# The sum x + h formed once beside the first layer norm, in place of three GpSimd additions a turn

## What was changed

The three GpSimd additions a turn (`base`) and the loads of x for them are gone. In their place GpSimd adds h to x once for each half of the rows, in place, in two additions of 128 x 2048 elements, as soon as the half's layer norm is complete; ScalarE's queue stores both halves to a DRAM scratch in step 1 of turn 0 and, in step 5, waits until both stores have landed. From turn 1 on, ScalarE's queue loads the base one row block (32 KB) at a time, in steps 5 and 7 of the turn before and 1 and 3 of the turn itself; the last addition of `add_sum` reads it there. Turn 0 reads it from SBUF. Since `x_all` now has to live longer, the squares of the second half go to a part of `words` that is not yet filled.

```diff
+        base_dram = nc.dram_tensor("base_rows", [T, P, D], F32, kind="Internal").ap()
...
-        x_sup, x1_sup = super_rows(79 * KB), super_rows(80 * KB)
+        base_sup, x1_sup = super_rows(79 * KB), super_rows(80 * KB)
...
-        sq_all = [early[:, 4 * HD:5 * HD].rearrange("p (t d) -> p t d", t=HALF), x_all[:, 0]]
+        sq_all = [early[:, 4 * HD:5 * HD].rearrange("p (t d) -> p t d", t=HALF),
+                  words[:, NS - 2:NS, :, :, :].rearrange("p s t b w -> p (s t b w)").bitcast(F32).rearrange(
+                      "p (t d) -> p t d", t=HALF)]
...
 # ScalarE
-                act.dma_start(x_sup, x_sups[0]).then_inc(x_landed, 16)
+
+                def store_base():
+                    for k in range(2):
+                        act.wait_ge(base_ready[k], 1)
+                        act.dma_start(base_dram[k * HALF:(k + 1) * HALF].rearrange("t q d -> q t d"), x_all[:, k]
+                                      ).then_inc(base_stored, 16)
+
+                def load_base(turn, b):
+
+                    act.dma_start(base_sup[:, b, :], base_dram[turn * NB + b]).then_inc(base_in[b], 16)
...
-                        if r == 6 and not last_turn(turn):
-                            act.wait_ge(base_built, turn + 1)
-                            act.dma_start(x_sup, x_sups[turn + 1]).then_inc(x_landed, 16)
+                        if first(turn) and r == 1:
+                            store_base()
+                        if first(turn) and r == 5:
+                            act.wait_ge(base_stored, 32)
+                        if r in (1, 3) and not first(turn):
+                            load_base(turn, r // 2 + 2)
+                        if r in (5, 7) and not last_turn(turn):
+                            load_base(turn + 1, r // 2 - 2)
...
 # GpSimd
-                pool.wait_ge(h_ready[0], 1)
-                pool.wait_ge(h_ready[1], 1)
-
-                def base(turn):
-
-                    wait_apart(pool, x_landed, turn * 16 + 16)
-                    if not first(turn):
-                        pool.wait_ge(centred, done(turn))
-                        wait_apart(pool, x1_stored, turn * 16)
-                    hp = h_parts[:, bass.ds(turn * SUP, SUP), :, :]
-                    for c in range(3):
-                        ins = nc.gpsimd.tensor_tensor(x1_sup, x_sup if c == 0 else x1_sup, hp[:, :, c, :], ALU.add)
-                        link(ins)
-                    pool.sem_inc(base_built, 1)
+                for k in range(2):
+                    pool.wait_ge(h_ready[k], 1)
+                    nc.gpsimd.tensor_tensor(x_all[:, k], x_all[:, k], h_all[:, k], ALU.add).then_inc(base_ready[k], 1)
+                pool.wait_ge(base_ready[0], 1)
...
-                    xb = x1_sup[:, r, :]
-                    nc.gpsimd.tensor_tensor(xb, xb, a[:, 0, :], ALU.add).then_inc(sum_added, 1)
+                    if first(turn):
+                        base = x_all[:, 0, r, :]
+                    else:
+                        if r == 0:
+                            pool.wait_ge(centred, done(turn))
+                            wait_apart(pool, x1_stored, turn * 16)
+                        wait_apart(pool, base_in[r], turn * 16)
+                        base = base_sup[:, r, :]
+                    nc.gpsimd.tensor_tensor(x1_sup[:, r, :], base, a[:, 0, :], ALU.add).then_inc(sum_added, 1)
...
-                    base(turn)
                     for r in range(NB):
                         add_sum(turn, r)
```

More of the change, by code:

```diff
@@ L183, in gnn_two_layers @@
         adj_rows = adj.rearrange("(b q) j -> b q j", q=P)
-        x_sups = x.rearrange("(s b q) d -> s q b d", q=P, b=SUP)
         x1_sups = x1_dram.rearrange("s q (b d) -> s q b d", b=SUP)
@@ L231, in gnn_two_layers @@
         s_copied, wh_copied, exp_ready, g_built = sem("s_copied"), sem("wh_copied"), sem("exp_ready"), sem("g_built")
-        x_landed, base_built = sem("x_landed"), sem("base_built")
+        base_ready, base_stored = [sem("base_ready0"), sem("base_ready1")], sem("base_stored")
+        base_in = [sem(f"base_in{b}") for b in range(SUP)]
         x1_stored, wh_stored, s_stored = sem("x1_stored"), sem("wh_stored"), sem("s_stored")
@@ L996, in between @@
                     pool.wait_ge(pair_stored, 2 * NE * 16 + 16)
-                LINKS = 3 + 2 * NB + 5
+                LINKS = 2 * NB + 5
                 count = [0]
```

## What the kernel has to compute

```python
h = jnp.maximum(_layernorm(x), 0.0)
x = x + (jnp.matmul((adj == 1).astype(x.dtype), h) + h)   # layer 0
h = jnp.maximum(_layernorm(x), 0.0)
x = x + gnn(h, adj)       # layer 1: masked softmax attention over the edges, @ (h @ weight_w), + bias
```

## The kernel as it stood

| what | value |
|---|---|
| median of 3 runs | 1482.0 us (1476.55 to 1483.78) |
| span of the profiled execution | 1479.6 us |
| busy share of the span: PE, DVE, ACT, POOL | 86%, 82%, 58%, 23% |
| 60 to 110 us: DVE busy, DMA share, GB/s | 42.45 of 50 us, 0.97, 375 |
| 110 to 250 us: the same | 127.03 of 140 us, 0.99, 379 |
| 250 to 400 us: the same | 137.88 of 150 us, 0.92, 334 |
| 400 to 640 us: the same | 222.52 of 240 us, 0.94, 334 |
| 640 to 810 us: the same | 156.08 of 170 us, 0.95, 359 |
| `base` additions on GpSimd | 48, 53.3 us in all, 1111 ns mean |
| `copy_sum` of the third row block of turn 0 (step 5) | starts at 75.68 us |

### Profiler output for the unedited kernel

How to read it: one execution, slowest core, us unless ns; L and a number is a source line. 1 busy time by engine, 2 the same in 40 slices (tenths; PEclk the granted TensorE clock), 3 DMA queues, 4 the chain that set the end, 5 groups by cost and what they waited for, 6 DMA issues and landing times. The chain is left out here.

```text
span 1479.6 us, 43884 instructions
## 1 busy us (share of the span) xinstructions
PE 1270.8 (86%) x16613; PEld 1223.8 (83%) x16613; DVE 1213.6 (82%) x2504; ACT 857.4 (58%) x1519; POOL 345.7 (23%) x485
## 2 busy tenths in 40 slices
PE   0677887898789779879787798999999999999997
PEld 0676777788779678778677798999999999998997
DVE  7989989989999999999899777778787766676664
ACT  3222222434534543543222688999989999898992
POOL 3223442343453353154325220000000000000000
PEclk9889889799999999899988999999999999999999
DMA  7799999998899899999999201000110000000000
GB/s 253 288 374 397 385 376 361 350 343 318 318 351 327 321 338 341 312 330 350 356 375 379 81 5 52 23 21 21 25 33 16 9 9 16 16 16 16 2 9 9
DMA packets 77458, 293.07 MB, mean 198 GB/s; under 512 B 31264, under 2 KB 41504, under 8 KB 44592
## 3 DMA queue, kind: packets, MB, share of 16 engines
q1 hardware_dynamic: 55456, 283.17, 52.1%
q10 hardware_dynamic: 21904, 8.51, 2.2%
HBM read 283.20 MB, written 8.45 MB: 197 GB/s over the span
## 5 line engine op out<-in xcount | busy, mean ns | idle before, releaser
L360 PE MATMUL psum<-gparts,arena 128*128 128x195 bf16 x7168 | 619.0, 248 | 15.3 <-issue 12.4
L360 PEld LDWEIGHTS psum<-gparts,arena 128*128 128x128 fp8e4 x7168 | 616.4, 98 | 17.7 <-issue 16.8
L309 ACT ACTIVATE arena<-arena,d_col 128x512 int8<-128x512 f32 x896 | 554.3, 709 | 53.0 <-DVE arena L341 50.0
L644 PE MATMUL psum<-arena 128*128 128x192 bf16 x4096 | 416.2, 268 | 57.3 <-DVE arena L464 50.6
L644 PEld LDWEIGHTS psum<-arena 128*128 128x128 fp8e4 x4096 | 382.2, 107 | 70.7 <-issue 62.9
L446 DVE TENSOR_SCALAR arena<-arena 128x2048 fp8e4<-128x2048 int32 x256 | 327.0, 1311 | 27.0 <-DMA arena<-adj 17.8
L773 ACT ACTIVATE arena<-psum 128x512 uint16<-128x512 f32 x128 | 75.8, 593 | 281.8 <-PE psum L630 197.7
L630 PEld LDWEIGHTS psum<-pack,arena 128*128 128x128 fp8e4 x4096 | 116.1, 96 | 132.2 <-issue 130.8
L630 PE MATMUL psum<-pack,arena 128*128 128x16 bf16 x4096 | 122.0, 170 | 119.3 <-DVE arena L446 119.2
L317 DVE TENSOR_SCALAR arena<-words 128x512 uint16 (+1 forms) x448 | 97.7, 291 | 112.7 <-PE psum L360 108.2
L341 DVE TENSOR_TENSOR arena<-arena 128x2048 uint16<-128x2048 uint16 x112 | 140.7, 1256 | 35.6 <-ACT arena L309 28.7
(11 more groups left out here) (108 smaller groups left out, 776.6 us busy)
## 6 DMA issues: line engine op xcount, KB each, us to landing
arena<-adj SPq DMA_DIRECT2D x256, 1024.0 KB, 7.9
arena<-s_row SPq DMA_DIRECT2D x16, 256.0 KB, 3.4
partial_sums<-gparts ACTq DMA_DIRECT2D x16, 130.0 KB, 5.4
arena<-partial_sums SPq DMA_DIRECT2D x8, 260.0 KB, 2.8
arena<-x ACTq DMA_DIRECT2D x16, 128.0 KB, 13.0
x_rows<-arena ACTq DMA_DIRECT2D x16, 128.0 KB, 5.2
wh_rows<-arena ACTq DMA_DIRECT2D x16, 128.0 KB, 10.8
gparts<-s_row SPq DMA_DIRECT2D x16, 128.0 KB, 4.2
```

The source lines that it names most:

```text
L309: last = nc.scalar.activation(sign[:, h % 2, k, :], s_rows[:, par, :], ACT.Sign, bias=d_col[:, t:t + 1])
L360: last = nc.tensor.matmul(psum[:, 4 * par + b, g * 3 * DE:(g + 1) * 3 * DE], m[:, slot, (h % 2) * HC + k, b * P:(b + 1) * P].bitcast(FP8), ...
L644: last = nc.tensor.matmul(psum[:, bank, 0:3 * D], m8[:, t, :], h_parts[:, tt, :, :].rearrange("p c d -> p (c d)"), start=(tt == 0), stop=( ...
```

## Forecast, written ahead of the run

Up to about 810 us VectorE was taken to pace most turns and the DMA engines about four. Turns -14, early additions +5.5 and store +14 summed to +5.5 us, so 1487 us, range 1472 to 1501 us.

## Measured

Change in run time: +0.8%.

| | median us | range | ratio to before (95% interval) |
|---|---|---|---|
| before, same chip | 1479.36 | 1476.55 to 1483.78 (7 runs) | |
| changed | 1490.75 | 1485.28 to 1501.3 (7 runs) | 1.008 (1.0058 to 1.0103) |

The changed kernel is 11.4 us, or 0.8%, slower. Its profiled execution, the quickest of its seven, has a span of 1483.5 us, 3.9 us above that of the kernel before; so the trace shows where time is lost, and the sizes are taken from the medians.

The account below looks back on a forecast made before the run.

Parts of the forecast that it names:

- its largest single chance: Outcome for the whole kernel: slower, chance 0.40, against 0.36 within 0.5% and 0.24 faster.
- the gain promised in every turn: Adjacency turns: without 48 GpSimd additions VectorE gains 1.2 us a turn in some twelve turns, about 14 us.
- the store's term: Turn 0: ScalarE waits for the 2 MB store, VectorE and adjacency loads run dry, about +14 us.
- only a tenth of the store: Turn 0, 17 us before the row 5 wait: only a tenth passes beside the adjacency; the store finishes alone.
- 24 ns of an engine: Store of 8192 packets, 512 for each engine: 24 ns for each small packet, so 12 us alone.
- The two additions over 2048 elements: Before and in turn 0: VectorE as if locked out, about 7 us, less 1.5 us, so +5.5 us.
- the first turn's three additions: Turn 0: its own three GpSimd additions go, 1.5 us taken off the cost of the two large ones.
- The first four turns: About four turns where the DMA engines, 0.97 to 0.99 busy from 60 to 250 us, set the pace: no gain.
- The row loads: Later turns: asked for a half turn ahead and replacing an equal load, 0 us.

## Looking back

### Why the prediction was nearly right, and which term was too large

The forecast was 1487 us with a range of 1472 to 1501, a small loss inside 0.5%, though its largest single chance, 0.40, was on a larger loss. Measured were 1490.75 us, a loss of 0.8%. The direction and the main cause held; the sum was some 6 us short, for the gain promised in every turn was too large, and the store's term came out by another way than forecast.

**The main cause: turn 0 stands still for the store.** The 2 MB of x + h leave SBUF in 8192 packets of 256 bytes, and ScalarE waits in step 5 of turn 0 until all have landed. It waited 17.6 us; no packed words were evacuated, and VectorE idled 13.0 us in one piece. With only the scratch's layout changed, so that the same 2 MB went out in packets of 8 KB, the stores landed in 6.0 us in place of 29.3 and the kernel took 1478.55 us where the changed one took 1490.07: 11.5 us. Without store and wait, and with the row loads reading x, it was 14.9 us faster. The forecast had +14 us for both.

**Its size was right, the way there was not, so the size is partly luck.** The forecast let only a tenth of the store pass in 17 us before the wait, beside reads that never pause, and had the rest drain alone. In fact 22 us lay before the wait and 4437 of 8192 packets had gone. Beside the reads it was a tenth indeed, 822 packets in 15 us; but the large GpSimd addition just ahead had held VectorE's clamps, the adjacency reads had run dry, and 3615 packets went between 61 and 68 us, most of them with the engines to themselves. The stall came out long all the same. Of its 14 us the forecast had some 11 for nine tenths of the store alone, which left the reads 3 us to run dry; they went on for 12 us into the wait, and 662 packets of the store passed beside them. Only then did the last 3125 go, in about 5 us. Nor did a packet take 24 ns of an engine, as the forecast had it: 6.2% of 16 engines for 12 us, over 662 packets, is 18 ns. The Trainium skill ("DMA: Bandwidth & Descriptors", section "Queues, rings and completion order") has each DMA engine go round robin between its queues, switching after a whole packet, which there is a group of some 9 to 17 descriptors. This trace agrees that the queues take turns: in 12 us the queue of 256-byte packets moved 662 of what the profile counts as packets (0.17 MB), its neighbour 659 (4.80 MB). How many go in one turn no run shows.

**The two additions over 2048 elements.** The forecast had VectorE locked out for the length of both, about 7 us. VectorE lost about 8.5 us beside them (4.36 us for an operation over 32 elements, 6.66 us for two clamps), since the additions took 4.55 and 5.42 us. Of that the later, read-bound turns made up a part, and put back alone the additions cost 5.9 us. The forecast's term was near by two errors that offset each other. The Trainium skill ("SBUF — State Buffer", section "SBUF: two separate sides") calls the port pair that VectorE and GpSimd share an exclusive lock, held for the whole instruction, which a VectorE operation needs in a two-port mode, or with two inputs in SBUF beside a GpSimd operation that reads SBUF. This trace agrees with the lock, with the small operation ending 0.04 us after the addition beside it; in which mode that operation ran, it doesn't show.

**The term that was mis-sized: the gain in every turn.** The forecast took 1.2 us a turn in twelve turns, 14 us, and 1.5 us for the first turn's three additions, 15.5 us in all. With the early additions and the store left out and the row loads reading x, the kernel was 8.7 us faster than the kernel before. The 1.2 us were read as if the place beside the clamps would stay empty. In the turn that the trace was read at, it doesn't: the small additions that add up a row block's parts (`add_sum`), which had waited behind the three large ones, start earlier, and run beside the same clamps. The stretched operations, two clamps and the unpack's first five, take 2.48 + 0.54 + 1.01 = 4.0 us, where 2.83 + 0.89 + 1.14 = 4.9 us were taken before and 2.35 + 0.41 + 0.89 = 3.65 us are undisturbed. So some 0.8 us a turn are gained there, and the eleven turns after the fourth got shorter by as much (556.2 to 547.4 us). That the small additions are the reason for the missing 0.4 us is read from this place; no run leaves them out. The first four turns, held by the reads, were counted as gaining nothing, and gained 1.2 us together.

**What was left open.** By these traces the turns and the start gained 13 us, and the medians show 8.7. A part of the difference lies in which executions were profiled. The kernel before has a span of 1479.6 us in its profile, longer than any of the 25 spans of its runs beside the experiments (at most 1479.2, median 1476.2), and the kernel without early additions and store was profiled at 1465.9 us, about 1.5 us under its median. So the gains per turn above are on the high side, and which turns hold the difference no trace shows. Besides, in three of the five profiles with row loads, one or two turns between 380 and 510 us last about 55.1 us and not 52.7. In three of these four turns VectorE's wait for the second layer's first products (L320, waiting for L688 of TensorE) is 3.2 us and not 1.1. The row of the waits view, from the profile of the changed kernel run again, 396 to 450 us:

```profile
DVE words L320 <- PE psum L688: 3.2, 1, 3.2
```

Why a turn falls into that was not tried, and neither was another place for ScalarE's wait.

The row loads, forecast at nothing, cost nothing that could be seen: the kernel with them and without additions and store is faster than the kernel before.

### What to carry to other kernels

Work moved out of a loop to "once at the start" has to be priced where it lands. Here the turns gained 8.7 us together, and two large GpSimd additions and one store in front of the loop gave back more than twice that sum, 20.8 us. Lay out a scratch for its writer when the writer is waited for: 2 MB in 8 KB packets cost 3.4 us, no more than the scatter of the runs, in 256-byte packets 14.9 us. For a transfer beside a busy queue, count packets and not bytes: both queues got the same number through. And when an interfering operation is taken away, look which operation was queued behind it, before the whole stretch is booked as gained.

### What the runs showed of the hardware

- The 256-byte packets of the store and the large ones of the adjacency (7.3 KB in the mean) went one for one while both queues had work: 822 to 823 in 15 us, 662 to 659 in the next 12 us. At that pace the 256-byte queue moves 14 GB/s (0.17 MB in 12 us). With the adjacency queue at rest, from 61 to 66 us, it moved 0.77 MB. What the small-packet transfer took here depended mostly on what else was queued.
- A busy share of 0.99 did not mean that the DMA engines could move no more: from 110 to 250 us they moved 379 GB/s before, and 391 GB/s at 1.00 after the change.
- Two GpSimd additions of the same shape took 4.55 and 5.42 us, the second beside two VectorE clamps, the first of which had started 0.16 us before it.
